# A selective scan rebuilt: state groups outside, row blocks inside, and half of the products made in turned layout

**Profile.** How to read it: one execution, slowest core, us unless ns; L and a number is a source line. 1 busy time by engine, 2 the same in 40 slices (tenths; PEclk the granted TensorE clock), 3 DMA queues, 4 the chain that set the end, 5 groups by cost and what they waited for, 6 DMA issues and landing times. The chain is left out here.

```text
span 3665.8 us, 45726 instructions
## 1 busy us (share of the span) xinstructions
PE 2977.5 (81%) x13432; PEld 1246.5 (34%) x13433; DVE 2743.4 (75%) x4989; ACT 1863.1 (51%) x3761; POOL 1081.6 (30%) x876
## 2 busy tenths in 40 slices
PE   8846666766657779999999999999999998729993
PEld 3312222222222645322333332333332322616662
DVE  6758899999998446898889988898886754523335
ACT  6753444444433114556776777777777766202221
POOL 0007878988788104310002100101000012240003
PEclk9867888888888889999999999999999999759997
DMA  3253555344650415400011000100000000641113
GB/s 152 106 143 91 123 126 112 95 96 120 126 122 24 154 37 154 109 12 7 7 34 32 13 7 22 38 13 13 11 11 2 2 4 14 235 155 32 32 33 102
DMA packets 184602, 249.44 MB, mean 68 GB/s; under 512 B 35074, under 2 KB 112132, under 8 KB 184052
## 3 DMA queue, kind: packets, MB, share of 16 engines
q1 hardware_dynamic: 148356, 166.77, 15.6%
q10 hardware_dynamic: 29568, 58.72, 7.7%
q0 software_dynamic: 6512, 21.89, 1.7%
HBM read 173.27 MB, written 73.66 MB: 67 GB/s over the span
## 5 line engine op out<-in xcount | busy, mean ns | idle before, releaser
L1411 ACT ACTIVATE xt<-s_p 128x512 f32<-128x512 f32 (+3 forms) x2304 | 1115.1, 582 | 482.5 <-PE s_p L1307 480.8
L1433 DVE TENSOR_REDUCE s_mx<-s_p 128x1 f32<-128x512 f32 x1792 | 1096.8, 681 | 168.4 <-PE s_p L1296 168.1
L1296 PE MATMUL s_p<-s_ks,s_qs 96*128 96x512 bf16 (+3 forms) x2304 | 821.2, 365 | 37.6 <-DVE s_mx L1433 29.0
L555 PE MATMUL s_p_y<-s_hC,ident 128*128 128x512 f32 x1024 | 559.9, 699 | 354.7 <-POOL s_hC L421 354.3
L1307 PE MATMUL s_p<-s_qs,s_ks 99*128 99x512 bf16 (+3 forms) x2304 | 821.0, 365 | 20.0 <-ACT xt L1411 10.6
L517 DVE TENSOR_TENSOR_SCAN s_h<-s_p_dA,s_state,s_h 128x512 f32<-128x512 f32 x512 | 615.0, 1264 | 40.4 <-POOL s_h L411 29.6
L421 POOL TENSOR_TENSOR s_hC<-s_h,s_rep 128x2048 f32<-128x2048 f32 x128 | 577.1, 4517 | 100.5 <-DVE s_h L517 55.1
L1262 POOL TENSOR_SCALAR_AFFINE_SELECT xt<-xt 128x128 f32<-128x128 f32 x512 | 150.8, 294 | 1445.2 <-ACT xt L1411 1420.4
L464 ACT ACTIVATE s_p_dA<-s_delta,s_A 128x512 f32<-128x512 f32 x512 | 346.4, 688 | 367.5 <-DVE s_h L517 365.8
L1326 PE MATMUL s_p_oT<-xt,s_v 128*17 128x512 f32 (+3 forms) x4608 | 516.0, 564 | 0.0
L555 PEld LDWEIGHTS s_p_y<-s_hC,ident 128*128 128x128 f32 x1024 | 218.4, 224 | 695.9 <-POOL s_hC L421 455.7
(11 more groups left out here) (214 smaller groups left out, 2351.8 us busy)
## 6 DMA issues: line engine op xcount, KB each, us to landing
s_rep<-bc ACTq DMA_DIRECT2D x56, 1024.0 KB, 21.1
qk<-s_ks SPq DMA_DIRECT2D x66, 128.0 KB
sz<-s_sz SPq DMA_DIRECT2D x32, 256.0 KB, 2.4
u<-s_u SPq DMA_DIRECT2D x32, 256.0 KB, 2.7
delta<-s_delta SPq DMA_DIRECT2D x32, 256.0 KB, 2.0
s_delta<-delta SPq DMA_DIRECT2D x32, 256.0 KB, 12.0
s_u<-u SPq DMA_DIRECT2D x32, 256.0 KB, 11.9
s_sz<-sz SPq DMA_DIRECT2D x32, 256.0 KB, 12.0
```

What stands on the lines that cost most here:

```text
L555: mm = nc.tensor.matmul(p_y[d % 2][:], ident[:], hC[q % RA][:, n, :], start=False, stop=g == NG - 1 and n == GN - 1)
L1296: mm = nc.tensor.matmul(p[:, 0:w], qs[0:SR, q_slot(ph), hh * TC + i * P:hh * TC + (i + 1) * P], ks[0:SR, k_slot(G, kc), hh * TC:hh * TC + ...
L1411: nc.scalar.activation(pt[j % RPQ][:, hh, off:TC], p_2[k % R2B][:, off:TC], ACT.Exp, scale=DH ** -0.5).then_inc(exp_ready, 1)
L1433: nc.vector.reduce_max(mx[:, ph % 2, hh * 4 + i, kc:kc + 1], p_1[n % R1B][:, 0:w], AXX).then_inc(s1_taken, 1)
```

**Timings so far.**

| what | before |
|---|---|
| median of 3 runs | 3661.36 us |
| the profiled execution's own time | 3667.78 us |
| its span in the trace | 3665.8 us |
| mean granted TensorE clock | 0.909 |
| VectorE busy, whole span | 2743.4 us (75%) |
| TensorE busy, whole span | 2977.5 us (81%) |
| ScalarE busy, whole span | 1863.1 us (51%) |
| GpSimd busy, whole span | 1081.6 us (30%) |
| VectorE's first product of the scan stage | 254.13 us from the span's start |
| last gate product of the scan stage | 1190.12 us |
| VectorE waiting in the stage for delta*u in PSUM | 34.6 us, 8 times |
| VectorE waiting in the stage for GpSimd's product | 29.6 us, 7 times |
| VectorE waiting in the stage for rows of B | 10.5 us, once |

**Reference program.**

```python
deltaA = jnp.exp(jnp.einsum('bld,dn->bldn', delta, A))
dBu = jnp.einsum('bld,bln,bld->bldn', delta, Bm, u)
def step(state, inp):
    dA_t, dBu_t, C_t = inp
    state = dA_t * state + dBu_t
    y_t = jnp.einsum('bdn,bn->bd', state, C_t)
    return (state, y_t)
...
y = ys.transpose(1, 0, 2) + u * D_param
y = y * jax.nn.silu(z)
```

**Modification.** The loop is turned round: the groups g are outside and the row blocks d inside, so that B and C are needed four rounds long per group and are held in two buffers of one group each. Of the 16 rounds of a chunk, 8 (groups 1 and 3) take their products another way: delta*u is turned by TensorE to have the steps on the partitions, ScalarE multiplies it there with the turned B as a scale per partition (128x512, four times a state), and TensorE turns the result back into PSUM, where the scan reads it; exp(delta*A) of these rounds goes to SBUF. Of the other rounds, VectorE does the product in 6 and GpSimd in 2. TensorE's adds run three rounds behind, and y of all four row blocks stays in PSUM for the whole chunk. All loops over chunks are unrolled, and all loads are issued by SyncE. The core of the diff:

```diff
-    RH, RA, RD, RU = 4, 4, 4, 2
-    POOL_G = (3,)
-    DVE_G = [g for g in range(NG) if g not in POOL_G]
-    REP_ORDER = [("B", 0), ("B", 1), ("B", 3), ("C", 0), ("B", 2), ("C", 1), ("C", 2), ("C", 3)]
-    AHEAD = {13: [("B", 0)], 14: [("B", 1), ("C", 0)], 15: [("B", 2), ("B", 3), ("C", 1)]}
-    BEHIND = {0: [("C", 2)], 1: [("C", 3)]}
+    NT = NC * Q
+    RH, RA, RD, RC, RB = 4, 3, 3, 2, 2
+    LAG = 3
+    B_G = [0, 2]
+    PE_G = [1, 3]
+    POOL_Q = (9, 11)
+    DVE_Q = [q for q in range(Q) if q // ND in B_G and q not in POOL_Q]
+    MAKE = {0: (0, 0), 1: (0, 1), 2: (0, 2), 3: (0, 3), 8: (1, 0), 9: (1, 1), 10: (1, 2), 11: (1, 3)}
...
+    def kind(T):
+        q = T % Q
+        return "PE" if q // ND in PE_G else "POOL" if q in POOL_Q else "DVE"
...
-        rep = m.sb("s2_rep", [P, 2, NS, TC])
+        rep_b = [m.sb(f"s2_rep_b{i}", [P, GN, TC]) for i in range(RB)]
+        rep_c = [m.sb(f"s2_rep_c{i}", [P, GN, TC]) for i in range(RC)]
...
+        duT = m.sb("s2_duT", [P, JT, ND * P])
+        dubT = m.sb("s2_dubT", [P, GN, JT, ND * P])
+        dA = [m.sb(f"s2_dA{i}", [P, TC]) for i in range(RD)]
...
-        p_dA = [m.ps(f"s2_p_dA{i}", [P, TC]) for i in range(RD)]
-        p_du = [m.ps(f"s2_p_du{i}", [P, 1, TC]) for i in range(RU)]
-        p_y = [m.ps(f"s2_p_y{i}", [P, TC]) for i in range(2)]
-
-        vec_in, exp_a, a_ready, state_ready = S("vec_in"), S("exp_a"), S("a_ready"), S("state_ready")
-        chunk_in = [S(f"chunk_in{d}") for d in range(ND)]
-        rep_in = {(kind, g): S(f"rep_in{kind}{g}") for kind in "BC" for g in range(NG)}
-        da_ready, du_ready, du_copied = S("da_ready"), S("du_ready"), S("du_copied")
+        p_op = [m.ps(f"s2_p_op{i}", [P, TC]) for i in range(RD)]
+        p_m = m.ps("s2_p_m", [P, 1, TC])
+        p_y = [m.ps(f"s2_p_y{i}", [P, TC]) for i in range(ND)]
...
+                for T in range(NT):
+                    c, q, g, d = of(T)
+                    if g == 0 and c + 1 < NC:
+                        sp.wait_ge(d_done, c * ND + d + 1)
+                        load_inputs(c + 1, d)
+                    if q == 5 and c + 1 < NC:
+                        sp.wait_ge(turned, (c + 1) * NTAKE)
+                        load_rows(c + 1)
+                    if d == ND - 1 and g in B_G:
+                        i = c * len(B_G) + B_G.index(g) + RB
+                        if i < NC * len(B_G):
+                            n_dve = sum(x <= T for x in DVE_AT)
+                            n_pool = sum(x <= T for x in POOL_AT)
+                            sp.wait_ge(dbu_ready, n_dve)
+                            if n_pool:
+                                sp.wait_ge(pool_dbu, n_pool)
+                            load_b(i)
...
+                    if T >= 1 and (T - 1) % ND == ND - 1:
+                        i = (T - 1) // ND + RC
+                        if i < NC * NG:
+                            sp.wait_ge(hc_ready, T)
+                            load_c(i)
+                    if g == 0 and c:
                         store(c - 1, d)
-                        load(c, d)
+                        load_gate(c, d)
...
+                    pool.wait_ge(scanned, (T + 1) * GN)
+                    if T >= RA:
+                        pool.wait_ge(sum_done, T - RA + 1)
+                    pool.tensor_tensor(hC[T % RA][:], h[T % RH][:], rep_c[i % RC][:], ALU.mult).then_inc(hc_ready, 1)
+                    if 9 <= q < 9 + ND and c + 1 < NC:
+                        delta_u(c + 1, q - 9)
+                    if T + 3 in POOL_AT:
+                        product(T + 3)
...
             @block.scalar
             def _(act):
+                def take_rows(c):
+                    act.wait_ge(turned, c * NTAKE + 1)
+                    nc.scalar.copy(bT[:], p_m[:, 0, 0:JT * NS].rearrange("p (t n) -> p t n", n=NS)).then_inc(turned_taken, 1)
+
+                def take_du(c, t):
+                    act.wait_ge(turned, c * NTAKE + t + 2)
+                    nc.scalar.copy(duT[:, t, :], p_m[:, 0, :]).then_inc(turned_taken, 1)
+
+                def copy_du(T):
+
+                    c, q, g, d = of(T)
+                    n = DVE_AT.index(T)
+                    act.wait_ge(du_ready, c * ND + d + 1)
+                    act.wait_ge(turned_taken, (c + 1) * NTAKE)
+                    if n:
+                        act.wait_ge(dbu_ready, n)
+                    nc.scalar.copy(p_m[:, 0, :], du[:, d, :]).then_inc(du_copied, 1)
+
+                def make(c, i, n):
+
+                    last = (c * len(PE_G) + i) * ND * GN
+                    if last:
+                        act.wait_ge(back_mm, last - GN + n + 1)
+                    act.wait_ge(turned_taken, (c + 1) * NTAKE)
+                    at = PE_G[i] * GN + n
+                    for t in range(JT):
+                        mul = nc.scalar.activation(dubT[:, n, t, :], duT[:, t, :], ACT.Copy, scale=bT[:, t, at:at + 1])
+                    mul.then_inc(made, 1)
...
+                for T in range(NT):
+                    c, q, g, d = of(T)
+                    if q == 0 or g == 0:
+                        act.wait_ge(du_in[d], 32 * (c + 1))
+                    for n in range(GN):
+                        k = T * GN + n
+                        wait_scans(act, k - RD + 1)
+                        to = dA if kind(T) == "PE" else p_op
+                        nc.scalar.activation(to[k % RD][:], delta[c % 2][:, d, :], ACT.Exp,
+                                             scale=A[:, d, g * GN + n:g * GN + n + 1]).then_inc(da_ready, 1)
+                    if q in MAKE:
+                        make(c, *MAKE[q])
+                    if T:
+                        keep_state(T - 1)
+                    if c + 1 < NC:
+                        if q == 13:
+                            take_rows(c + 1)
+                        elif q in (14, 15):
+                            take_du(c + 1, 2 * (q - 14))
+                            take_du(c + 1, 2 * (q - 14) + 1)
+                    if T + 1 in DVE_AT:
+                        copy_du(T + 1)
...
             @block.vector
             def _(dve):
+                for T in range(NT):
+                    c, q, g, d = of(T)
+                    hb = h[T % RH]
+                    if kind(T) == "POOL":
+                        dve.wait_ge(pool_dbu, POOL_AT.index(T) + 1)
+                    elif T >= RH:
+                        dve.wait_ge(state_ready, T - RH + 1)
+                        dve.wait_ge(hc_ready, T - RH + 1)
+                    if kind(T) == "DVE":
+                        n, i = DVE_AT.index(T), c * len(B_G) + B_G.index(g)
+                        dve.wait_ge(du_copied, n + 1)
+                        dve.wait_ge(b_in[i % RB], 16 * (i // RB + 1))
+                        nc.vector.tensor_tensor(hb[:], p_m[:].to_broadcast([P, GN, TC]), rep_b[i % RB][:],
+                                                ALU.mult).then_inc(dbu_ready, 1)
+                        dve.wait_ge(dbu_ready, n + 1)
+                    for n in range(GN):
+                        k = T * GN + n
+                        at = g * GN + n
+                        dve.wait_ge(da_ready, k + 1)
+                        if kind(T) == "PE":
+                            dve.wait_ge(back_mm, PE_AT.index(T) * GN + n + 1)
+                            first, second = dA[k % RD], p_op[k % RD][:]
+                        else:
+                            first, second = p_op[k % RD], hb[:, n, :]
+                        nc.vector.tensor_tensor_scan(hb[:, n, :], first[:], second, state[:, d, at:at + 1],
+                                                     ALU.mult, ALU.add).then_inc(scanned, 1)
+                    if T >= Q and q < ND:
+                        epilogue(c - 1, q)
+                for d in range(ND):
+                    epilogue(NC - 1, d)
...
             @block.tensor
             def _(pe):
+                def turn_du(c, t):
+                    pe.wait_ge(turned_taken, c * NTAKE + t + 1)
+                    pe.wait_ge(du_ready, (c + 1) * ND)
+                    for d in range(ND):
+                        tr = pe.transpose(p_m[:, 0, d * P:(d + 1) * P], du[:, d, t * P:(t + 1) * P], ident[:])
+                    tr.then_inc(turned, 1)
+
+                def turn_back(T, n):
+
+                    c, q, g, d = of(T)
+                    k = T * GN + n
+                    pe.wait_ge(made, (c * len(PE_G) + PE_G.index(g)) * GN + n + 1)
+                    wait_scans(pe, k - RD + 1)
+                    for t in range(JT):
+                        tr = pe.transpose(p_op[k % RD][:, t * P:(t + 1) * P], dubT[:, n, t, d * P:(d + 1) * P], ident[:])
+                    tr.then_inc(back_mm, 1)
...
+                pe.wait_ge(diag_ready, ND)
+                turn_rows(0)
+                for t in range(JT):
+                    turn_du(0, t)
+                for T in range(NT + LAG):
+                    c, q, g, d = of(T)
                     for n in range(GN):
```

(219 more changed lines are left out.)

67 lines of the change are left out of this document (8 added, 59 removed).

**Effect.** Change in run time: -1.1%.

The median is 3622.45 us (3620.3 to 3623.26, 4 runs) against 3663.45 us of the kernel before in the same comparison: a ratio of 0.989, with a 95% interval of 0.9874 to 0.9905. The change saves 41 us; 111 us were forecast. The profiled execution took 3623.26 us, its span is 3621.5 us.

The account below looks back on a forecast made before the run. VectorE was taken to set the pace in the scan stage, with TensorE slower in the turned rounds. From 3661 us, 136 saved in eight chunks and 25 added for start and tail gave 3550 us, range 3510 to 3605.

Parts of the forecast that it names:

- VectorE's busy time: Scan stage: VectorE busy 108.6 us a chunk; six of twelve products go, 13.6 us less, 95 us stay.
- ScalarE and GpSimd as sums: Scan stage, per chunk: ScalarE near 70 us with 32 copies, GpSimd about 89 us; neither is the limit.
- TensorE's rate: Eight rounds with turned products: TensorE needs 1.3 to 1.35 us a scan against VectorE's 1.20; 3 to 5 us more per chunk.
- Turning delta*u at the chunk's end: Chunk's end, on TensorE through one bank, alternating with ScalarE: may cost 1 or 2 us more a chunk.
- The waits in the sum: Scan stage: some 8 us of VectorE's roughly 117 us chunk are waits; the forecast is 100 us a chunk.
- Start and tail: Before the first scan, an estimated 15 us for turning all delta*u; tail with four epilogues some 10 us longer; 25 together.
- The way to slower: Rounds with transposes: TensorE at its lower clock, 2.6 us a scan, 45 us more a chunk, near 3860 us; slower 0.08.
- the forecast 136 us in the chunks: Scan stage: 17 us saved in each of eight chunks, from about 117 to 100 us, 136 us in all.

**Why the prediction missed.**

The direction was right, the size was not: 3550 us (3510 to 3605) were forecast and 3622.45 us measured. The change took 48 products off VectorE, as priced, and cut its busy time in the scan stage by 88.7 us (841.85 to 753.15 us), but VectorE stood still there for 122.2 us instead of 85.8. The main cause of the small gain is two orders of work on engines that are not the bottleneck: GpSimd finished the last row block of the next chunk's delta*u too late, and SyncE issued the stores of the output too late. With both put right and nothing else changed the kernel took 3564.32 us, 58 us less, which is inside the forecast range.

- **VectorE's busy time: right, in part by luck.** The prediction left 95 us a chunk after six of twelve products were gone; the trace has 753.15/8 = 94.1 us. It started from one window with 108.6 us of work, where the mean of the eight chunks was 841.85/8 = 105.2 us, and it did not count that the scans fed by TensorE would themselves be busy longer (322.6 us, and 306.2 us with three quarters of the transposes left out, 2 us a chunk). The two errors nearly cancel.
- **ScalarE and GpSimd as sums: right.** 70 us a chunk were forecast for ScalarE, 551.57/8 = 68.9 us were measured; 89 us for GpSimd against 84.8 us. The prediction concluded that both stay below VectorE and so cost nothing, and for GpSimd that is the failed step: a sum over the chunk says nothing of the moment at which one product is needed.
- **TensorE's rate: right.** It was priced at 1.3 to 1.35 us a scan in the rounds whose products TensorE turns, and the trace shows 1.30 at a granted clock of 1.00. The price of 3 to 5 us a chunk is in keeping with the run that left out three quarters of the transposes: the stage shrank from 875.38 us to 838.82 us (the window from 260.78 to 1099.60), 4.6 us a chunk, smaller waits included. The Trainium skill, in "TensorE: Matmul & The Clock Gate", section "Part 4: PE-mode transpose", gives about 275 ns for a 128x128 bf16 transpose in one kernel's context; the record of a single f32 transpose at the full clock here agrees (272 to 273 ns), but in a row they follow one another every 0.11 us, and that is the figure which the sum needed.
- **Turning delta*u at the chunk's end: the failed step.** For turning the next chunk's delta*u on TensorE the prediction added 1 or 2 us a chunk. That took the transposes and their one PSUM bank into account, but not that TensorE waits for all four row blocks, with the turned products of the running scans behind that wait in its queue. GpSimd makes one row block after each of rounds 9 to 12 and is late by then: in the first chunk its multiplication with C starts at most 0.2 us behind the scans up to round 6, but 3.9 and 5.0 us behind after each of the two products of delta*u with B, 4.5 us long, that it makes on top, and still 3.9 us in round 12. With the last three row blocks each made one round earlier, and nothing else changed, the kernel took 3581.64 us, and VectorE's waits for turned products went from 59.6 to 22.5 us, 5.3 us for each of the seven chunk boundaries. That is more than the 2.6 to 3.3 us for which TensorE stood still, in part, by the traces, because it then ran at its lower clock: the granted clock was 0.52 for the 3.4 us after a pause of 3.32 us, and four transposes took 1.09 us, where they took 0.60 us with delta*u made earlier. Over the first twelve records after a pause this makes 0.8 to 1.7 us.
- **The stores: not foreseen.** The prediction read neither SyncE's order nor the cut from four yz buffers to two. The store of a row block stood behind SyncE's wait for TensorE's diagonal product, which comes three rounds late by the change's own lag; in six chunks VectorE waited 5.3 to 5.7 us, 32.3 us in all. With the store issued ahead of that wait alone the kernel took 3594.83 us. The Trainium skill, in "Perfetto Trace Analysis", section "Optimization Strategy", says that the same gap coming back on the engine that should be saturated can mean too few buffers for the next tile. The trace agrees in part: the gap is a wait for one of two buffers, yet it vanished with the same two once the store left earlier.
- **The waits in the sum: put at nothing.** The forecast of 100 us a chunk is 95 us of work and some 5 us for TensorE's pace and the turning of delta*u. Of the 8 us that VectorE already waited in a chunk it kept none, and gave no reason. The old waits did go: for delta*u in PSUM, GpSimd's products and rows of B VectorE had waited 74.7 us in the stage, and 4.3 us of that kind are left. But others came, and it waited 15.3 us a chunk (122.2/8). With both orders put right it is still 62.5/8 = 7.8 us: waits for turned products (26.7 us in all, most of 0.4 to 0.5 us each) and waits for ScalarE, most of 0.45 to 0.85 us.
- **Start and tail: too dear.** 25 us were added; the first product came 6.6 us later (254.13 to 260.70), and from the last scan's end to the last gate product's end it took 10.3 us where it had been 9.1. The error had the helpful sign and hid 17 us of the other. That the kernel with both orders put right comes within 15 us of the forecast is in part this luck, as its chunks take 102.2 us and not 100.
- **The way to slower did not come.** The prediction feared that TensorE would run at its lower clock through all rounds with transposes, and put that at near 3860 us. TensorE's granted clock in the stage rose from 0.82 to 0.88, with the engine busy for 655.57 of 875.38 us instead of 578.72 of 927.62. The lower clock did cost time for some 3 us after the pause at each chunk boundary, as said above.

In sum: of the forecast 136 us in the chunks 52 came; 58 us of the difference are shown to be the two orders. The other 26 are 2.2 us a chunk above the forecast of 100 even then, in smaller waits that no run took apart one by one, and the reading of 117 us for a chunk that is 116.0.

**What to carry to other kernels.**

When a change moves work off the bottleneck, price the engines it moves to twice: by their sum, and by the moment at which each of their results is needed. For every in-order queue that a diff rewrites, a DMA-issuing one too, write down what stands ahead of each item that the bottleneck engine will wait for; a store behind a wait on another engine is a buffer that comes free that much later. A pause can also cost more than its length: here some 3 us in which TensorE stood still cost VectorE 5.3 us. A repeated wait at the same place of each chunk is read by asking what its releaser was waiting for, not by adding speed to the releaser.

**What the runs showed of the hardware.**

- A slower pace can hide in busy time. Where nothing holds them up, scans follow one another every 1.20 us with records of 1.26 us; the records overlap, and busy time counts the overlap once. In the rounds whose products TensorE turns they follow one another every 1.30 us with records of 1.28 us, and no idle time is shown. So those 256 scans were busy for 322.6 us, and for 306.2 us when TensorE had a quarter of the transposes, though the mean record only went from 1.275 to 1.262 us.
- After a pause of 3.32 us TensorE's granted clock was 0.52 for 3.4 us, where it had been 0.95 over the 11.6 us of work before the pause. The record of a transpose was 421 ns then, and 273 ns at a granted clock of 1.00.
- ScalarE's multiplication of 128x512 by a scale per partition from SBUF to SBUF took 162.8/256 = 0.64 us each in a row, with records of 0.71 us; a copy of the same size out of PSUM, with pauses between, has records of 0.59 us.
- A load of 1 MB of B or C rows landed in 8.8 us at the median, where it had been 21.1 us. The loads now come one at a time over the chunk, where before up to three were issued together near its end; that this is the reason was not tested.
